# A token, attention and feed-forward tower on eight cores: image 0's tokens by matrix products, evenly dealt slots, and a forward transform split between GpSimd and VectorE

## The chip, the cores and the metric

One Trainium2 chip; the program runs on its 8 cores, each with 4 of the 32 images and with no exchange between them. The time is the device time of the slowest core in microseconds. Engines: TensorE (PE; PEld is its weight load), VectorE (DVE), ScalarE (ACT), GpSimd (POOL), and SyncE (SP), which only issues transfers.

## The reference, cut to what matters

```python
# x: 32 images of 256 x 256
cur = img
for _ in range(3):                              # forward Haar transform
    cur, h, v, d = dwt2(cur); details.append((h, v, d))
rec = cur * sigmoid(cur.reshape(B, -1) @ Wa + ba)[:, :, None]
for (h, v, d), (Wd, bd) in zip(reversed(details), params):
    w = softmax(stack([h, v, d]).reshape(B, -1) @ Wd + bd)
    rec = idwt2(rec, h * w[:, 0], v * w[:, 1], d * w[:, 2])
h = rec                                         # 256 tokens of 256 numbers per image
n = layernorm(h)
k, q, v = n @ Wk, n @ Wq, n @ Wk                # 16 heads of 16; values are the keys
h = h + softmax(q k^T * 256**-0.5) v @ Wo + bo
z = layernorm(h) * gamma_ln + beta_ln
w_q = clip(round(W / (mean|W| + eps)), -1, 1)   # ternary weights
h = h + clip(z * 128 / max|z|, ...) @ w_q * (max|z| * mean|W| / 128)
```

## The kernel before, in words

Every engine has its own instruction list, written out by hand, and engines are tied by semaphores. An engine runs its list in order, so a wait holds up all that is behind it. The four images of a core (0 to 3) come as two pairs, g = 0 and 1. A pair lies in `img[g]`, 64 partitions for each image, each partition with an 8 x 128 block.

**Ramp.** VectorE transforms pair 0 forward (`forward`, three levels), forms ten gate products (`gate_product`, L573), whose sums TensorE makes; `gate_logits`, `gate_values` and ScalarE's `gate_exp` make the gates, and the transform back ends in `back_columns` (L275, L276), which sets `rec_ok`. Four transfers `token_block_in` (L304), two issued by SyncE and two by ScalarE, bring images 0 and 1 into `h1`, with a token per partition and half. Meanwhile VectorE takes pair 1 forward through two levels. `variance1` (L702, L705), GpSimd's `rstd` (L352, L353) and `normalised1` (L713) give the first layer norm. TensorE transposes it (`transposes`, L870) and projects it (`project`, L878): `plain` (L628) copies keys to `kp`, and ScalarE's `queries` and `keys` write `qx` and `kx`, spread by the parity of the head. In TensorE's waits stand `wake` matmuls (L1001) whose result nobody uses; `WARM` counts them. The ramp ends with `LEAD` = 12 pieces of score maxima ahead.

**Pieces, bursts and slots.** A piece (L916) is the score block of one head, whose row maxima VectorE takes (`negm`, L725). `maxima_rows` transposes eight heads' maxima on TensorE, `max_row` copies them to `mT`, and `max_rows` (L298) sends them with SyncE's queue into rows of `qx`, so that the second score product (L937) comes out with the maximum already subtracted; ScalarE takes its exponential (L505) and `values` (L979) multiplies four heads by the values. A slot is the 16 heads, h = 0 to 15, of one image. At each even h TensorE issues a `burst`: two heads' scores and the two pieces `LEAD` heads further on. Without pieces left it issues four heads at once. A piece needs the maxima of the burst before to be done (two banks, `ps_m`), a score the exponentials of the burst before.

Between the bursts stands the rest, by h: `values` of four heads, the next images' transposes and projections (`project_steps`), keys turned to values by token (`keys_by_token`, `evac_values`), and for the image before: `tokens`, `normalise`, the product with Wo (`by_token`, L885) and the residual (`project_out_steps`). For the image two before: `variance2`, `normalised2`, GpSimd's scale and shift, and z's transposes. In slot 0 the second pair's gates are made, ScalarE scales its bands at h = 1, 2, 3 (`gate_scale`), GpSimd does its whole transform back (L269 to L276) and sets `rec_ok`, SyncE brings its tokens, and VectorE takes their statistics at h = 12 and 14. Image 2 is projected in slots 0 and 1, image 3 wholly in slot 1. The ternary weights are made at once at h = 8 of slot 1.

**Tail.** Behind the last slot come the last four heads' values, the last projections, the second norms, the feed-forward products (`feed_forward`, L1092), the clipping and the four outputs.

```python
def score_free(n):
    if n % HC == 0:
        pe.wait_ge(mrow_in[i % 2], 64 * (i // 2) + 32 * (half + 1))
def piece_free(g):
    elif g >= LEAD:
        pe.wait_ge(max_ok, g - 1)
```

## Time and profile before

| | |
|---|---|
| median of 3 runs | 173.91 us (173.77 to 174.03) |
| profiled execution | 174.27 us; span of its slowest core, 6: 172.2 us |
| spans of the cores | 169.7 to 172.2 us; mean granted clock 0.94 to 0.96 |
| busy, share of the span | PE 72%, PEld 49%, DVE 60%, ACT 42%, POOL 16% |
| chain that ended last | PE 48%, DVE 24%, DMA 9%, ACT 8%, issue 6% |
| transfers | 6.40 MB, mean 37 GB/s |

### The profile page before, as it was taken

The page shows a single profiled execution, that of the slowest core. Times are in us where ns is not written, and L with a number is a line of the kernel's source. Part 1 is how long each engine was busy: PE and PEld are TensorE (multiplying, and loading weights), DVE is VectorE, ACT ScalarE, POOL GpSimd, SP SyncE. Part 2 cuts the span into 40 slices and gives each one's busy share as a digit, 9 for nine tenths or more (in the row PEclk, how much of TensorE's full clock was granted, in tenths as well). Part 3 has the DMA queues.
Part 4 walks back from the last instruction along what each step waited for, and adds up shares of the span by engine and source line. Part 5 has one row for each costly group of instructions (what it writes and reads, how often), then busy time and mean ns, then how long its engine had stood idle before and what let it go on. Part 6 is the DMA issues. An engine that isn't in the chain of part 4 may idle for free.

```text
span 172.2 us, 3016 instructions; the slowest of 8 cores (169.7 to 172.2 us)
## 1 busy us (share of the span) xinstructions
PE 123.3 (72%) x1088; PEld 83.5 (49%) x1088; DVE 102.8 (60%) x284; ACT 71.6 (42%) x154; POOL 27.5 (16%) x44
## 2 busy tenths in 40 slices
PE   0001997799946786589969669678789687999890
PEld 0001785566634444246546445345545445577770
DVE  1687997788863424741727625566756453248891
ACT  2000400533747435341865263746364574633250
POOL 5000004000025950250200000001050025001100
PEclk9999999999975569956999999999999999999999
DMA  4997031000000050000000000000000000000015
GB/s 142 221 283 294 3 78 44 0 0 4 2 0 0 6 121 3 2 0 4 2 0 5 0 0 5 1 0 6 0 0 6 0 2 6 0 0 4 0 48 198
DMA packets 4046, 6.40 MB, mean 37 GB/s; under 512 B 512, under 2 KB 2624, under 8 KB 3904
## 3 DMA queue, kind: packets, MB, share of 16 engines
q1 hardware_dynamic: 3488, 5.95, 12.0%
q10 hardware_dynamic: 544, 0.26, 0.7%
q8 instruction: 9, 0.15, 0.4%
q14 instruction: 5, 0.04, 0.1%
HBM read 4.05 MB, written 1.05 MB: 30 GB/s over the span
## 4 chain that ended last, share of the span: by engine, by line
PE 48%; DVE 24%; DMA 9%; ACT 8%; issue 6%; SPq 1%; POOL 1%; DVEq 0%; ACTq 0%
PE ps_s L937 20%; DVE negm L725 13%; DMA gw<-gate_w 6%; PE ps_o L979 5%; PE ps_a L878 5%; DVE prob L573 3%; PE ps_a L870 2%; DMA h<-img 2%; PE ps_m L916 2%; PE ps_m L1092 2%; ACT prob L505 2%; PE ps_b L885 2%; ACT qx L405 2%; ACT kx L430 1%; PE ps_a L893 1%
## 5 line engine op out<-in xcount | busy, mean ns | idle before, releaser
L725 DVE TENSOR_REDUCE negm<-ps_m 128x2 f32<-128x512 f32 x58 | 38.0, 687 | 43.1 <-PE ps_m L916 41.4
L505 ACT ACTIVATE prob<-ps_s 128x512 f32<-128x512 f32 x58 | 32.6, 597 | 45.7 <-PE ps_s L937 40.7
L937 PE MATMUL ps_s<-qx,kx 32*128 32x256 f32 x232 | 36.2, 430 | 21.1 <-DVE negm L725 14.5
L937 PEld LDWEIGHTS ps_s<-qx,kx 32*128 32x128 f32 x232 | 23.5, 203 | 30.8 <-ACT prob L505 16.4
L916 PE MATMUL ps_m<-kp,qx 32*128 32x256 f32 x232 | 36.2, 433 | 1.1 <-ACT qx L405 0.8
L916 PEld LDWEIGHTS ps_m<-kp,qx 32*128 32x128 f32 x232 | 21.9, 203 | 1.9 <-issue 1.9
L979 PE MATMUL ps_o<-prob,vaug 128*32 128x256 f32 x256 | 18.4, 408 | 0.0
L1001 PE MATMUL ps_s<-w_attn,ident 128*128 128x256 f32 x40 | 11.6, 452 | 2.5 <-DVE gate L603 2.3
L878 PE MATMUL ps_a<-xnT,w_attn 128*128 128x256 f32 x32 | 9.9, 457 | 2.7 <-ACT attT L405 1.4
L997 PE MATMUL ps_o<-gpart,blk 128*128 128x10 f32 x4 | 0.9, 289 | 14.6 <-DVE gpart L573 14.6
L1001 PEld LDWEIGHTS ps_s<-w_attn,ident 128*128 128x128 f32 x40 | 9.0, 232 | 4.5 <-issue 2.4
L979 PEld LDWEIGHTS ps_o<-prob,vaug 128*32 128x32 f32 x256 | 6.9, 113 | 8.2 <-issue 5.6
L363 POOL TENSOR_SCALAR rs<-mv 128x2 f32<-128x2 f32 x4 | 0.8, 193 | 55.2 <-DVE mv L757 55.2
L878 PEld LDWEIGHTS ps_a<-xnT,w_attn 128*128 128x128 f32 x32 | 6.8, 225 | 5.4 <-issue 1.8
L573 DVE CUSTOM_DVE_ANT_0 prob<-coef,gw 128x48 f32<-128x48 f32 (+3 forms) x20 | 8.4, 470 | 0.5 <-DMA gw<-gate_w 0.4
L878 PE MATMUL ps_b<-xnT,w_attn 128*128 128x256 f32 x32 | 8.0, 389 | 0.0
L997 PEld LDWEIGHTS ps_o<-gpart,blk 128*128 128x128 f32 x4 | 0.9, 250 | 14.7 <-issue 14.6
L405 ACT ACTIVATE qx<-ps_b,parity 128x512 f32<-128x512 f32 (+1 forms) x10 | 5.5, 600 | 5.6 <-PE ps_b L878 5.6
L405 ACT ACTIVATE oT<-ps_o 128x256 f32<-128x256 f32 x16 | 6.3, 391 | 3.1 <-PE ps_o L979 3.1
L405 ACT ACTIVATE xnT<-ps_a 128x512 f32<-128x512 f32 x3 | 1.8, 604 | 12.7 <-PE ps_a L870 12.7
L430 ACT ACTIVATE kx<-ps_a,parity 128x512 f32<-128x512 f32 (+1 forms) x10 | 6.4, 692 | 0.9 <-DVE kp L628 0.8
L878 PEld LDWEIGHTS ps_b<-xnT,w_attn 128*128 128x128 f32 x32 | 5.8, 190 | 1.7 <-issue 1.0
(156 smaller groups left out, 203.1 us busy)
## 6 DMA issues: line engine op xcount, KB each, us to landing
gw<-gate_w SPq DMA_DIRECT2D x1, 1152.0 KB, 10.1
img<-x SPq DMA_DIRECT2D x2, 512.0 KB, 8.3
out<-prob SPq DMA_DIRECT2D x4, 256.0 KB, 2.1
h<-img SPq DMA_DIRECT2D x6, 128.0 KB, 2.8
w_attn<-attn_w SPq DMA_DIRECT2D x1, 512.0 KB, 12.4
w_ffn<-ffn_w SPq DMA_DIRECT2D x1, 512.0 KB, 12.4
w_rows<-rows SPq DMA_DIRECT2D x1, 384.0 KB, 13.6
gw<-gate_w SPq DMA_DIRECT2D x1, 368.0 KB, 6.6
```

The source lines that it names most:

```text
L405: return act.activation(to, from_, ACT.Copy, scale=scale)
L430: last = act.activation(kx[:, i, here, odd], ps[:, 0:size * T].rearrange("p (f t) -> p f t", f=size), ACT.Identity, bias=parity[:, 1 - odd ...
L505: act.activation(flat(prob[:, h % 8]), score_bank(H * i + h)[:], ACT.Exp, scale=SCALE).then_inc(exp_ok, 1)
L573: done = dve.tensor_tensor_reduce(out=junk[:, start:start + size], in0=data, in1=gw[:, start:start + size], scale=1.0, scalar=0.0, op0=ALU ...
L725: dve.tensor_reduce(negm[:, i % 2, half, :, n % HC], scores, AX.X, ALU.max, negate=True).then_inc(max_ok, 1)
L870: last = pe.transpose(ps[:, e * T + c * P:e * T + (c + 1) * P], tile[:, c, e * P:(e + 1) * P], ident[:])
L878: last = pe.matmul(ps[:, here], w_attn[:, 1 - side, e, f * P:(f + 1) * P], xnT[:, i % 2, e], start=(e == 0), stop=(e == EC - 1))
L885: last = pe.matmul(ps[:, c * E:(c + 1) * E], tileT[:, e, c * P:(c + 1) * P], w[:, e], start=(e == 0), stop=(e == EC - 1))
L916: done = pe.matmul(piece_bank(g)[:, c * T:(c + 1) * T], qx[rows, i, half, odd, c * P:(c + 1) * P], kp[rows, i, half], start=True, stop=True)
L937: done = pe.matmul(score_bank(n)[:, c * T:(c + 1) * T], kx[rows, i, half, odd, c * P:(c + 1) * P], qx[rows, i, half, odd], start=True, sto ...
L979: last = pe.matmul(ps_o[j * 2 * D:(j + 1) * 2 * D, 0:T], vaug[:, i, c, HC * (quad // 2) + 2 * j + quad % 2], prob[:, (4 * quad + j) % 8, c ...
L1001: pe.matmul(ps[:, 0:E], ident[:], w_attn[:, 0, 0], start=True, stop=True)
```

## The change

- Image 0's tokens are made by TensorE: `tokens_by_rows` multiplies the 32 rows of each half of its transform by matrices of zeros and ones (`spread`), 8 matmuls into two PSUM banks, behind the wake-ups. VectorE takes statistics and the norm from PSUM in four parts; ScalarE copies the tokens to `h1`. Image 1 still comes by two transfers, one on SyncE's queue and one on ScalarE's. The last step back of pair 0 is done in two halves (`rec_part`).
- GpSimd does level 0 of the second pair's forward transform, with image 0's `rstd` between its first and last two passes; VectorE does levels 1 and 2 behind both norms.
- `LEAD` is 8. Only image 0 is projected in the ramp. The rows of the maxima travel in quarters of four heads (`QUADS`), one transfer each instead of two for eight; the whole count stays 16. Keys and queries are projected, copied and spread by halves for every image; `keys` reads `kp` instead of PSUM.
- Each slot has the same order. TensorE, behind the burst at h: 0: values of the image before (heads 12 to 15), keys by token, transposes of the next image; 2: first half of the next image's keys, tokens, maxima rows; 4: values, first half of the queries; 6: tokens, second half of the keys, maxima rows; 8: values, transposes of the heads; 10: Wo, z's transposes, maxima rows; 12: values, Wo; 14: second half of the queries, maxima rows. In slot 0 what has no image before is missing: the second pair's gate sums stand at h = 0 and five wake-ups at h = 0, 8, 10, 12 (`WARM_SLOT`).
- ScalarE takes the gate exponential at h = 3 of slot 0 and scales the second pair's bands at h = 5, 7 and 9. SyncE issues image 2's tokens ahead of image 1's first maxima rows, and image 3's behind them.
- VectorE: second pair's gate logits at h = 1, gate values at h = 3, the next image's key copies at h = 3 and 7, statistics of images 2 and 3 at h = 11 and 13; ternary weights in three portions (h = 5, 9, 11 of slot 1); residual and second statistics both at h = 15.
- In slot 3 the last 8 heads go as two bursts of four; z of image 1 is transposed in it and no longer in the tail.

The diff's core; the slots' order is told above:

```diff
-LEAD = 12
+LEAD = 8
+QUADS = H // 4
+FOURS = H * (NI - 1) + 8
 LAST_ORDER = (2, 0, 3, 1)
-WARM = (9, 8, 2)
+WARM = (9, 7, 5)
+WARM_SLOT = {0: 1, 8: 1, 10: 2, 12: 1}
...
-                for i in range(GI):
-                    rstd(i)
+                pool.wait_ge(x_in[1], 16)
+                pool.wait_ge(rec_part, 2)
+                cur, half, even, odd, bands = haar_views(1, 0)
+                pool.tensor_tensor(half[:, 0], cur[:, :, 0], cur[:, :, 1], ALU.add)
+                seq.link(pool.tensor_tensor(half[:, 1], cur[:, :, 0], cur[:, :, 1], ALU.subtract))
+                rstd(0)
+                pool.tensor_tensor(bands[:, 0::2], even, odd, ALU.add)
+                pool.tensor_tensor(bands[:, 1::2], even, odd, ALU.subtract).then_inc(fwd_done, 1)
+                rstd(1)
...
-                act.wait_ge(rec_ok, 1)
-                for i in range(GI):
-                    token_block_in(act, 0, i, 1)
+                act.wait_ge(rec_part, 2)
+                token_block_in(act, 0, 1, 1)
+                act.wait_ge(xn_ok, 1)
+                for b in range(CB):
+                    last = copy(h1[:, 0, :, b * CW:(b + 1) * CW], tokens_0[b])
+                last.then_inc(tok_ok, 1)
                 evac_xnT(0, ps_a)
...
+                    if h == 5:
...
+                        if t.s == 0:
+                            gate_scale(1, 2)
+                    if h == 7:
...
+                        if t.s == 0:
+                            gate_scale(1, 1)
...
+                    if h == 9:
...
+                        if t.s == 0:
+                            gate_scale(1, 0)
...
-                back_columns(dve, 0, 0).then_inc(rec_ok, 1)
-                dve.wait_ge(x_in[1], 16)
-                link(forward(dve, seq, 1, 0))
+                cur, half, even, odd, bands = haar_views(0, 0)
+                n = RB * CW // 4
+                for part in (slice(0, n), slice(n, 2 * n)):
+                    dve.tensor_tensor(cur[:, part, 0], half[:, 0, part], half[:, 1, part], ALU.add)
+                    last = dve.tensor_tensor(cur[:, part, 1], half[:, 0, part], half[:, 1, part], ALU.subtract)
+                    last.then_inc(rec_part, 1)
+                dve.wait_ge(rec_part, 2)
+                variance1_first()
+                normalised1_first()
+                variance1(1)
+                normalised1(1)
+                dve.wait_ge(fwd_done, 1)
                 link(forward(dve, seq, 1, 1))
-                variance1(0)
-                variance1(1)
-                normalised1(0)
-                normalised1(1)
                 link(forward(dve, seq, 1, 2))
                 dve.wait_ge(gprod, 1)
                 for n in (9, 6, 7, 8, 3, 4, 5):
                     gate_product(1, n)
                 plain(0, 0, ps_a)
                 gate_product(1, 0)
+                gate_product(1, 1)
                 for g in range(4):
                     piece(g)
-                gate_product(1, 1)
                 plain(0, 1, ps_a)
-                for g in range(4, 8):
+                for g in range(4, LEAD):
                     piece(g)
-                plain(1, 0, ps_a)
                 gate_product(1, 2, last=True)
-                for g in range(8, LEAD):
-                    piece(g)
-                gate_logits(1)
...
+            def variance1_first():
+                dve.wait_ge(tok_ps, 1)
+                for b in range(CB):
+                    for c in range(QC):
+                        last = dve.bn_stats(bn0[:, c, b], tokens_0[b][:, c])
+                link(last)
+                for c in range(QC):
+                    last = dve.bn_aggr(mv1[:, 0, c], bn0[:, c])
+                last.then_inc(var1_ok, 1)
+            def normalised1_first():
+                dve.wait_ge(rstd1_ok, 1)
+                for b in range(CB):
+                    for c in range(QC):
+                        last = dve.tensor_scalar(xn[:, 0, c, b * CW:(b + 1) * CW], tokens_0[b][:, c], mv1[:, 0, c, 0:1],
+                                                 rstd1[:, 0, c:c + 1], ALU.subtract, ALU.mult)
+                last.then_inc(xn_ok, 1)
...
+                    if h == 11:
+                        if t.s == 0:
+                            variance1(2)
+                        if t.s == 1:
+                            ternary_copies()
+                    if h == 13:
+                        if t.s == 0:
+                            variance1(3)
+                        if t.s == 1:
+                            normalised1(3)
+                    if h == 15:
+                        if t.s == 0:
+                            normalised1(2)
...
+            def tokens_by_rows():
+                rows_per = IP // CB
+                for r in range(RB // QC):
+                    if r % 2 == 0:
+                        pe.wait_ge(rec_part, r // 2 + 1)
+                    for b in range(CB):
+                        rows = slice(b * rows_per, (b + 1) * rows_per)
+                        last = pe.matmul((ps_c, ps_s[1])[b][:, 0:T], spread[rows, r], img[0][rows, r * T:(r + 1) * T],
+                                         start=(r == 0), stop=(r == RB // QC - 1))
+                last.then_inc(tok_ps, 1)
             def ramp():
                 gate_sums(0)
                 pe.wait_ge(attn_w_in, 16)
                 pe.wait_ge(gate_ok, 1)
                 wake(WARM[0])
-                pe.wait_ge(rec_ok, 1)
                 wake(WARM[1])
-                pe.wait_ge(var1_ok, 1)
+                tokens_by_rows()
                 wake(WARM[2])
                 pe.wait_ge(xn_ok, 1)
                 transposes(ps_a, xn[:, 0]).then_inc(xnT_ps, 1)
...
                 project(0, 0, 0, ps_a)
                 project(0, 0, 1, ps_b)
                 pe.wait_ge(xn_ok, 2)
+                pe.wait_ge(tok_ok, 1)
                 transposes(ps_s[1], xn[:, 1]).then_inc(xnT_ps, 1)
                 first_pieces(0)
                 pe.wait_ge(glog_ok, 1)
                 wake(1, ps_o)
-                pe.wait_ge(kx_ok, 1)
+                pe.wait_ge(kp_ok, 1)
                 project(0, 1, 0, ps_a)
                 pe.wait_ge(qx_ok, 1)
                 project(0, 1, 1, ps_b)
+                wake(1, ps_o)
+                pe.wait_ge(xnT_ok, 2)
+                maxima_rows(0, 0, ps_s[1])
                 first_pieces(4)
                 wake(1, ps_o)
-                pe.wait_ge(kx_ok, 2)
-                pe.wait_ge(xnT_ok, 2)
-                for f in range(EC):
-                    project(1, f, 0, ps_a)
-                maxima_rows(0, 0, ps_s[1])
-                first_pieces(8)
-                pe.wait_ge(qx_ok, 2)
-                for f in range(EC):
-                    project(1, f, 1, ps_b)
-                gate_sums(1)
-                pe.wait_ge(kx_ok, 3)
-                keys_by_token(0)
+                pe.wait_ge(mT_ok, 1)
+                maxima_rows(0, 1, ps_s[1])
+                wake(2, ps_o)
                 pe.wait_ge(max_ok, LEAD)
-                pe.wait_ge(mT_ok, 1)
+                pe.wait_ge(mT_ok, 2)
...
             tokens(i, 1, ps_b, [1])
-            pe.wait_ge(zb_ok, i - 1)
-            transposes(ps_y[2], z[:, i % 2]).then_inc(zT_ps, 1)
             for c in range(QC):
```

## Rows read from the trace of the kernel before

**Rows 1.** Slots 0 to 3, tail: busy PE, PEld, DVE, ACT, POOL; PEclk, DMA, GB/s.
```profile
46.10:79.90 33.80, 23.83 (x202) 14.19 (x202) 14.83 (x39) 15.19 (x38) 13.20 (x19) 0.70 0.08 17
79.90:110.00 30.10, 24.27 (x253) 15.97 (x252) 16.45 (x34) 17.00 (x34) 1.28 (x1) 1.00 0.01 2
110.00:133.30 23.30, 18.30 (x228) 11.54 (x228) 14.16 (x31) 11.63 (x25) 3.44 (x4) 1.00 0.01 2
133.30:152.50 19.20, 15.94 (x179) 10.04 (x178) 7.39 (x21) 11.00 (x23) 3.44 (x4) 1.00 0.01 2
152.50:172.20 19.70, 14.76 (x99) 11.75 (x98) 14.04 (x34) 5.88 (x12) 1.78 (x4) 1.00 0.15 54
```

**Rows 2.** TensorE in order of time, image 2's slot: start, duration, what, count.
```profile
115.28 0.48 PE L937 MATMUL ps_s<-qx,kx 32*128 32x256 f32 x2 [0.51 <-DVE negm L725]
...
117.94 0.48 PE L937 MATMUL ps_s<-qx,kx 32*128 32x256 f32 x2 [0.76 <-DVE negm L725]
...
119.01 1.07 PE L979 MATMUL ps_o<-prob,vaug 128*32 128x256 f32 x16
...
120.01 0.66 PE L987 MATMUL ps_b<-ident,oT 128*128 128x128 f32 x4
...
121.28 0.48 PE L937 MATMUL ps_s<-qx,kx 32*128 32x256 f32 x2
```

**Rows 3.** The same burst cycle on ScalarE and VectorE.
```profile
116.42 1.08 ACT L505 ACTIVATE prob<-ps_s 128x512 f32<-128x512 f32 x2 [1.19 <-PE ps_s L937]
...
116.50 1.29 DVE L725 TENSOR_REDUCE negm<-ps_m 128x2 f32<-128x512 f32 x2 [0.42 <-PE ps_m L916]
```

**Rows 4.** Wake-up matmuls (L1001) alone, in two stretches of the ramp.
```profile
17.50:22.40 4.90, 4.87 (x12) 3.98 (x13) 1.00 0.00 0
22.40:27.40 5.00, 4.99 (x24) 4.05 (x22) 1.00 0.48 105
```

**Rows 5.** VectorE in order of time, the ramp.
```profile
21.86 0.69 DVE L276 TENSOR_TENSOR img<-sd 128x512 f32<-128x512 f32 x1
...
26.49 0.75 DVE L702 BATCH_NORM_STATS2 bn<-h 128x6 f32<-128x256 f32 x2 [0.36 <-DMA h<-img]
...
28.66 0.73 DVE L713 TENSOR_SCALAR xn<-h,mv,rstd 128x256 f32<-128x256 f32 x2 [0.22 <-POOL rstd L353]
...
32.31 0.42 DVE L628 COPY kp<-ps_a 128x256 f32<-128x256 f32 x1
```

**Rows 6.** TensorE in order of time, from image 0's transposes to the second burst.
```profile
29.45 0.66 PE L870 MATMUL ps_a<-ident,xn 128*128 128x128 f32 x4 [0.74 <-DVE xn L713]
...
46.10 0.48 PE L937 MATMUL ps_s<-qx,kx 32*128 32x256 f32 x2 [0.32 <-DVE negm L725]
...
49.72 0.80 PE L937 MATMUL ps_s<-qx,kx 32*128 32x256 f32 x2 [2.47 <-DVE negm L725]
```

**Rows 7.** Groups by line and shape: busy us, mean ns of one.
```profile
L573 DVE CUSTOM_DVE_ANT_0 prob<-coef,gw 128x768 f32<-128x768 f32 x6 | 5.6, 952 | 0.4 <-DMA gw<-gate_w 0.4
...
L353 POOL TENSOR_TENSOR rstd<-ve,minus_half 128x2 f32<-128x2 f32 x4 | 2.9, 718 | 0.3
...
L269 POOL TENSOR_TENSOR sd<-coef 128x512 f32<-128x512 f32 x1 | 1.3, 1262 | 0.1
```

**Rows 8.** ScalarE, GpSimd and SyncE in slot 0, the second pair's way to its tokens.
```profile
53.48 1.29 ACT L405 ACTIVATE coef<-coef,gate 128x256 f32<-128x256 f32 x3
...
55.15 1.26 POOL L269 TENSOR_TENSOR sd<-coef 128x512 f32<-128x512 f32 x1
...
60.24 2.70 SPq L304 DMA_DIRECT2D h<-img  x4
...
h<-img SPq DMA_DIRECT2D x4, 128.0 KB, 2.7
```

**Rows 9.** TensorE: eight projection instructions of slot 1.
```profile
101.52 1.96 PE L878 MATMUL ps_a<-xnT,w_attn 128*128 128x256 f32 x8 [1.38 <-ACT attT L405]
```

**Rows 10.** A stretch of slot 0, columns as in group 1.
```profile
49.70:63.40 13.70, 11.27 (x84) 6.84 (x88) 4.40 (x8) 6.00 (x16) 10.11 (x14) 0.51 0.12 24
```

More of the change, by code:

```diff
@@ L178, in build @@
         mT_ok = sem("mT_ok")
-        mrow_in = [sem(f"mrow_in{b}") for b in range(2)]
+        mrow_in = [sem(f"mrow_in{q}") for q in range(QUADS)]
         sc_ps = sem("sc_ps")
@@ new lines, in slot, with evac_attT @@
+                    if h == 13 and t.has(1):
+                        evac_oT(i, 2)
+                        keys(i + 1, 1)
+                    if h == 15:
+                        if t.has(1):
+                            queries(i + 1, 1, ps_b)
+                            max_row(i + 1, 1, ps_c)
+                        else:
+                            evac_oT(i, 2)
+            def evac_attT(i):
+                act.wait_ge(attT_ps, i + 1)
+                copy(flat(attT[:]), ps_a[:]).then_inc(attT_ok, 1)
@@ L721, in piece @@
                 dve.wait_ge(msc_ps, g + 1)
[L722 to L723 removed]
+                if i >= 2 and g % 4 == 0:
+                    dve.wait_ge(mT_ps, quads_done(i - 2, n % H // 4))
                 scores = piece_bank(g)[:].rearrange("p (c t) -> p c t", c=QC)
@@ new lines, in slot @@
+                        burst(i, h)
+                    if h == 0:
+                        if t.has(-1):
+                            values(i - 1, 3)
+                        else:
+                            gate_sums(1)
+                        pe.wait_ge(kp_ok, halves_done(i, 1))
+                        if t.has(-2):
+                            pe.wait_ge(h2_ok, i - 1)
+                        keys_by_token(i)
+                        if t.has(-1) and t.has(1):
+                            pe.wait_ge(mT_ok, quads_done(i, 1))
+                            pe.wait_ge(xn_ok, i + 2)
+                            transposes(ps_c, xn[:, (i + 1) % 2]).then_inc(xnT_ps, 1)
@@ new lines, in slot @@
+                    if h in WARM_SLOT and t.s == 0:
+                        pe.wait_ge(v_ok, 1)
+                        wake(WARM_SLOT[h], ps_a)
+                    if h == 8 and not t.has(1):
+                        pe.wait_ge(attT_ok, i)
+                        pe.wait_ge(att_ok, 2 * i)
+                        for c in range(QC):
+                            last = by_token(ps_b, attT, wo, c)
+                        last.then_inc(proj_ps, 1)
+                        values(i, 1)
+                        pe.wait_ge(zb_ok, i - 1)
+                        transposes(ps_a, z[:, (i - 2) % 2]).then_inc(zT_ps, 1)
@@ L1085, in feed_forward, with heads_by_column @@
+                    if h == 12 and not t.has(1):
+                        pe.wait_ge(zT_ok, i - 1)
+                        tokens(i, 0, ps_a)
+                        values(i, 2)
+                        for c in range(QC):
+                            feed_forward(0, c)
+            def heads_by_column(i):
+                pe.wait_ge(att_ok, 2 * (i + 1))
+                transposes(ps_a, att).then_inc(attT_ps, 1)
             def feed_forward(i, c):
```

422 lines of the change are left out of this document (204 added, 218 removed).

## The prediction, made before the changed kernel was seen

> **What bounds the kernel now.** I read the cores first, then the page's slices, the chain that ended last, and the timeline of each engine on the slowest core. Five stretches come out of this [rows 1]. The ramp ends at 46.10, when the first burst of scores starts [rows 6]; slots 0 to 3 take 33.8, 30.1, 23.3 and 19.2 us, and the tail 19.7. No engine is full: in slots 0 and 1 TensorE is busy 23.8 and 24.3 us, VectorE 14.8 and 16.5 [rows 1].
>
> A burst is a loop through three engines. It starts at 115.28, the exponentials follow at 116.42, the maxima at 116.50 for 1.29 us, and the next burst waits for those maxima: 117.94, so 2.66 us [rows 2, 3]. TensorE issues a burst in 1.07 us (117.94 to 119.01) and then has 1.6 us free. The values behind it take 1.00, tokens and keys together 1.27, and such a burst lasts 3.34, their sum, because TensorE is full [rows 2]. So a burst costs the greater of 2.66 and TensorE's sum, and the distribution matters: slot 1 carries projections of image 3 as well, while slot 2 has none.
>
> The end of the ramp is VectorE's: it copies keys at 32.31 after image 0's statistics and the gate products [rows 5].
>
> **The ramp, worked out.** Image 0's tokens no longer go through a DMA. Reconstruction ends at 22.55 and statistics start at 26.49 [rows 5]; products could shorten these 3.9 us. But in the new order all 9+7 wake-ups stand ahead of the products, with no wait between. Each wake-up is two instructions. Until 22.4 us the stretch shows 12 instructions in 4.87 us (one reaches over the edge), 0.43 each; after it 24 in 4.99, 0.21 each [rows 4]. PEclk is 1.00 in both, but the paces are a factor of two apart, so I take the durations. From 17.53, 32 instructions are 11 at the slow pace and 21 at the other: about 26.9. The products are 16 instructions in two row groups, 8 steps of 0.215 plus a drain: tokens at 28.8, after the DMA's time.
>
> From there, on VectorE: four statistics of 128 elements and the aggregates 1.5 us (the old 256-element pair took 0.75 [rows 5]; I add for the extra two and PSUM); scale on GpSimd 1.1 (power 0.72 [rows 7]); normalising in four parts 1.0: 32.4. The old transposes ran at 29.45 [rows 6]. Then image 1's statistics end at 33.4, but its scale is queued on GpSimd behind two passes of 1.26 [rows 7] that start only after image 0's scale, at 31.4: the scale is out at 34.9. Normalising 0.8, the two short forward levels 1.7, seven gate products 1.4: the first key copy starts at 38.8, against 32.31 [rows 5]. Two gate products (0.9 each [rows 7]) now stand before the first maxima: 40.9; four maxima 2.4; second key copy 43.8; four pieces 1.2; four maxima to 47.5; their rows through TensorE and ScalarE 1.2: the first burst at 48.7. The bounds are 43.6, if the products ran at 22.7, and 50.1. In the new order TensorE idles from about 36.3 to 39.2; before, an idle 2.47 us ended in a burst whose first pair took 0.80 instead of 0.48 [rows 6]. So I take the lower level here, which stretches pieces and projections by 1.4 us, and the later value: **50.1, +4.0**. LEAD 8 instead of 12 is what keeps this from being worse: four pieces, and image 1's projections, are no longer in the ramp.
>
> GpSimd's four long passes take 5.0 us; on VectorE a pass is 0.69 [rows 5, 7]. The Trainium skill (GPSIMD Engine Reference, section Engine selection) gives two-input elementwise work to VectorE, with GpSimd about twice as slow; the trace agrees, 1.26 against 0.69. By its choice the passes would run in VectorE's idle time before 28.8, and image 1's scale would come about 0.5 us earlier.
>
> **Slot 0: -1.2.** Counting from the first burst, each with its exponentials from +1.14 and maxima from +1.22: second burst at 2.65, third at 5.45 (the row transposes of four maxima now need this burst's own maxima, so such a burst is 2.66+0.22). Gate values come at 6.6. ScalarE scales the smallest bands behind h=5, at 10.3, the middle ones behind h=7, at 12.6, the large ones behind h=9: 1.29 us [rows 8], to 16.4. GpSimd needs four passes of 1.26, to 21.5; SyncE issues two blocks 0.7 apart, and a block lands 2.7 us after issue [rows 8]: 25.0. VectorE runs in order and asks for them behind h=11, at about 17.3. It waits some 7.5 us. Queued behind are the maxima of h=12 and 13, and TensorE and ScalarE wait for those. Statistics 1.05 and two maxima 1.3: eighth burst at 27.5. After that idle time TensorE is at its lower level: burst 2.15, projection 1.9, rows 0.44: slot 1 at 32.0, +0.6 for what is still slow there. 32.6 against 33.8. Without the wait it would be 23 to 24. Before, the tokens were issued at 60.24, 14.1 us after the first burst [rows 6, 8]; now 21.5.
>
> **Slots 1 and 2: -6.7 and +0.1.** Eight projection instructions take 1.96 [rows 9], so one of four is 0.98 (0.95 in a stream); an output product is of the same form, 0.97. By h: 0: 1.07+1.0 values+0.6 keys+0.6 transposes = 3.27; 2: 2.84 to 2.88; 4: 1.07+1.0+0.95 = 3.02; 6: 2.88; 8: 2.66; 10: 2.88; 12: 1.07+1.0+0.97 = 3.04; 14: 2.88. Sum 23.4, against 30.1 and 23.3 [rows 1]. VectorE's additions per burst are at most 1.7 us, which its free part covers; ScalarE's cover is thinner behind h=7 (rows, then keys 1.0), where exponentials start 0.3 late. If that cover is gone each burst is 0.3 longer, 2.4 per slot. The row transfers have two bursts' time and lie hidden; their count is unchanged, 16, but the issues of the second image's tokens stand among them on SyncE, and those end before the rows are needed.
>
> **Slot 3 and tail: +1.6 and -0.45.** LEAD 8 makes four bursts with pieces and two of four heads. 2.7+2.8+2.7+3.3, then 1.07+1.95+1.0+0.55 = 4.6 and 1.07+0.6+1.0+2.1 = 4.7: 20.8 against 19.2 [rows 1]. From the tail go only z's transposes, about 0.45: 19.25.
>
> **Sum.** +4.0-1.2-6.7+0.1+1.6-0.45 = -2.65: span 169.5. The profiled time was 174.27 for a span of 172.2, 2.1 around it, and the median is 173.91, 0.36 below. From the median: **171.3 us**, own range 169 to 173.3.
>
> **Rivals.**
> *Slower: half clock through slot 0.* Before, 13.7 us of slot 0 showed 0.51 [rows 10], and bursts took 3.6 to 4.9 us. The new ramp has a second idle stretch, 2.3 to 2.6 us, just before the first burst. If the lower level holds over the first four bursts at 1.2 us each, that is +4.8: 176. It decides from 2.65 us on, two or three such bursts. For it: the idle time of 2.47 had this effect. Against: the added wake-ups and keys fill TensorE. The Trainium skill (TensorE: Matmul & The Clock Gate, section What's actually happening) says the throttled level is the default and activity lifts it; rows 4 and 10 agree. Chance 0.18.
> *No smoothing: ScalarE and VectorE, each in order, hold up the even slots.* Then slots 1 and 2 come to 25.8 each, +4.8: 176; half of it gives 173.7. This is the change not doing what it says. For it: 16 heads' exponentials and some 9.3 us of copies per slot (my count from the new order) on one queue. Chance 0.14.
> *Faster: the ramp is not late.* If TensorE reaches its upper level earlier, the 16 wake-ups shrink towards 7 us and tokens come 2.3 earlier, and without the lower level in the ramp 1.4 more: 167.6. Chance 0.16.
> *Faster: the wait for image 2's tokens is short.* The order speaks against it; up to -7: 164. Chance 0.04.
>
> **How the numbers follow.** Forecast 0.48. 0.2% is about what a measurement here can tell from no change: 173.56 to 174.26. Faster is the forecast nearly whole (0.46), both fast rivals (0.20) and a little of the others (0.02): 0.68. Same 0.07, slower 0.25. The range reaches from the late-free ramp, 167, to the slow rivals, 176.
>
> **What would show it.** Tokens' products starting at about 27 right behind the wake-ups; the first key copy near 39; the first burst at 49 to 50; VectorE waiting about 7 us for a DMA in slot 0, behind GpSimd's passes that end 21 to 22 us after the first burst; slots 1 and 2 within 0.5 us of each other near 23.5; slot 3 near 21. It is wrong if slots 1 and 2 differ or exceed 25, if the first burst comes before 46, or if slot 0 lasts under 28 or over 36 us.

## The result, and the profile after

The changed kernel takes 182.19 us (median of 4 runs, 181.82 to 182.5) against 173.84 us: a ratio of 1.048 [1.046, 1.050]. It is 8.3 us slower where 2.6 us less was forecast. The profiled execution took 182.5 us, its slowest core (6) has a span of 180.3.

First the stretches of that core; times answer to [rows 1], columns are the same, with the ramp added.

```profile
0.00:51.02 51.02, 27.09 (x133) 20.42 (x133) 32.57 (x128) 9.52 (x22) 8.80 (x16) 0.96 0.30 85
51.02:88.28 37.26, 27.49 (x220) 16.24 (x219) 15.69 (x43) 17.71 (x44) 13.21 (x19) 0.77 0.08 16
88.28:115.40 27.12, 24.79 (x245) 15.07 (x245) 16.15 (x36) 16.88 (x36) 1.26 (x1) 0.94 0.01 2
115.40:140.88 25.48, 23.64 (x248) 14.84 (x249) 15.10 (x33) 17.45 (x37) 3.44 (x4) 1.00 0.01 2
140.88:162.20 21.32, 18.50 (x204) 11.75 (x204) 10.75 (x28) 12.48 (x26) 4.31 (x6) 1.00 0.01 2
162.20:180.30 18.10, 14.31 (x95) 11.30 (x94) 12.34 (x29) 5.28 (x11) 0.88 (x2) 1.00 0.16 58
```

| stretch | before | forecast | after | missed by |
|---|---|---|---|---|
| ramp | 46.1 | 50.1 | 51.0 | +0.9 |
| slot 0 | 33.8 | 32.6 | 37.3 | +4.7 |
| slot 1 | 30.1 | 23.4 | 27.1 | +3.7 |
| slot 2 | 23.3 | 23.4 | 25.5 | +2.1 |
| slot 3 | 19.2 | 20.8 | 21.3 | +0.5 |
| tail | 19.7 | 19.25 | 18.1 | -1.15 |

The misses add up to the 10.8 us between the forecast span (169.5) and this one. Of the even dealing this much is there: slots 1 and 2 took 30.1 and 23.3 us and now take 27.1 and 25.5, with TensorE busy 24.8 and 23.6 us in them. But they last 3.7 and 2.1 us longer than their sums said, and slot 0 4.7; the ramp is near its forecast.

TensorE in order of time, from the ramp's products to the third burst (bursts are L1025, wake-ups L1089, the row transposes of the maxima L989):

```profile
25.81 1.89 PE L1089 MATMUL ps_s<-w_attn,ident 128*128 128x256 f32 x8
27.63 0.48 PE L1099 MATMUL ps_c<-img,spread 32*128 32x256 f32 x1
...
29.25 0.37 PE L1099 MATMUL ps_s<-img,spread 32*128 32x256 f32 x1
...
40.18 0.59 PE L1006 MATMUL ps_m<-kp,qx 32*128 32x256 f32 x2 [2.82 <-DVE kp L677]
...
49.70 0.38 PE L989 MATMUL ps_s<-ident,negm 128*4 128x128 f32 x2 [2.02 <-DVE negm L796]
...
51.02 0.80 PE L1025 MATMUL ps_s<-qx,kx 32*128 32x256 f32 x2
...
53.48 1.09 PE L982 MATMUL ps_a<-ident,kp 128*128 128x128 f32 x4
...
56.47 0.80 PE L1025 MATMUL ps_s<-qx,kx 32*128 32x256 f32 x2
...
58.49 2.08 PE L968 MATMUL ps_b<-xnT,w_attn 128*128 128x256 f32 x4
...
60.92 0.48 PE L1025 MATMUL ps_s<-qx,kx 32*128 32x256 f32 x2
```

The products stand right behind the wake-ups, at 27.63. TensorE then idles 2.82 us for the first key copy and 2.02 us for the last maxima. Behind each of them work runs at half pace: the first pair of a burst takes 0.80 us instead of 0.48, four projection instructions 2.08 instead of 1.13. The first burst lasts 5.45 us (to 56.47), the second 4.45.

The other cores of this execution have the same two idle times (2.82 to 2.86 and 1.99 to 2.02 us), but not all have the same bursts. Cores 0, 1, 3, 5 and 6 lose both first bursts to the half pace and core 7 the first alone (4.48 us). Cores 2 and 4 lose none; on core 4 the two last 3.48 and 3.24 us:

```profile
50.24 0.48 PE L1025 MATMUL ps_s<-qx,kx 32*128 32x256 f32 x2
...
53.72 0.49 PE L1025 MATMUL ps_s<-qx,kx 32*128 32x256 f32 x2
...
56.96 0.48 PE L1025 MATMUL ps_s<-qx,kx 32*128 32x256 f32 x2 [0.17 <-issue]
```

Even so the spans of cores 2 and 4 are 174.8 and 174.4 us, some 5 above the forecast: the clock in the first bursts is only one of the causes.

Then the stall of slot 0, on all engines:

```profile
71.79 1.27 POOL L273 TENSOR_TENSOR sd<-coef 128x512 f32<-128x512 f32 x1 [1.57 <-ACT coef L430]
...
75.58 1.28 POOL L280 TENSOR_TENSOR img<-sd 128x512 f32<-128x512 f32 x1
...
76.89 1.38 SPq L312 DMA_DIRECT2D h<-img  x2
...
80.38 0.75 DVE L773 BATCH_NORM_STATS2 bn<-h 128x6 f32<-128x256 f32 x2 [7.58 <-DMA h<-img]
...
82.74 0.79 PE L1025 MATMUL ps_s<-qx,kx 32*128 32x256 f32 x2 [5.84 <-DVE negm L796]
...
84.75 2.08 PE L968 MATMUL ps_b<-xnT,w_attn 128*128 128x256 f32 x4
86.62 0.64 PE L989 MATMUL ps_c<-ident,negm 128*4 128x128 f32 x2
88.28 0.80 PE L1025 MATMUL ps_s<-qx,kx 32*128 32x256 f32 x2 [1.02 <-ACT qx L430]
```

VectorE waits 7.58 us for image 2's tokens, behind GpSimd's last pass, which ends 25.8 us after the first burst; the maxima stand behind it, TensorE idles 5.84 us, and the next two bursts (5.54 and 4.67 us) are at half pace again.

Last, a piece of slot 2, where the granted clock is 1.00 throughout; the burst at 121.74 answers to the one at 121.28 in [rows 2].

```profile
114.43 0.38 PE L989 MATMUL ps_c<-ident,negm 128*4 128x128 f32 x2 [0.48 <-DVE negm L796]
115.40 0.49 PE L1025 MATMUL ps_s<-qx,kx 32*128 32x256 f32 x2 [0.59 <-ACT qx L430]
...
121.18 0.38 PE L989 MATMUL ps_c<-ident,negm 128*4 128x128 f32 x2
121.74 0.48 PE L1025 MATMUL ps_s<-qx,kx 32*128 32x256 f32 x2 [0.17 <-issue]
```

From the start of the transposes to the burst are 0.56 us, where I had summed 0.22; at the start of a slot 0.97 us, and the releaser there is ScalarE's query copy. Such bursts last 3.24 to 3.32 and 3.66 us against 2.88 forecast.

Beside the late ramp three theories stand: the clock (half pace after each idle time), the stall for image 2's tokens, and the gap ahead of a burst (waits that TensorE works off, and the query copy). GpSimd's part of the change is one more suspect. Each was taken out alone, then most of them together. A time below is a ratio to the kernel before, times 173.8; the ratio leaves out executions in which cores of a die ran slower, or that took over 1.5% more than the fastest, and where this matters the text gives them too.

### The profile page after: what moved, and what is told of

It reads as the page before. It is cut to its first block, busy times and chain, and to the rows that moved or that the text cites. A ratio compares the mean times of both kernels' runs of the same rounds, so it can differ in the third digit from the quotient of the medians.

```text
span 180.3 us, 3182 instructions; the slowest of 8 cores (174.4 to 180.3 us)
## 1 busy us (share of the span) xinstructions
PE 135.8 (75%) x1140; PEld 89.6 (50%) x1140; DVE 102.6 (57%) x295; ACT 79.3 (44%) x176; POOL 31.9 (18%) x48
## 3 DMA queue, kind: packets, MB, share of 16 engines
HBM read 4.05 MB, written 1.05 MB: 28 GB/s over the span
## 4 chain that ended last, share of the span: by engine, by line
PE 63%; DVE 11%; DMA 7%; issue 6%; POOL 5%; ACT 5%; SPq 1%; DVEq 0%; POOLq 0%
PE ps_s L1025 18%; PE ps_o L1067 8%; DMA gw<-gate_w 6%; PE ps_s L1089 5%; DVE negm L796 5%; PE ps_b L968 4%; PE ps_m L1006 3%; DVE prob L624 2%; PE ps_c L989 2%; PE ps_m L1247 2%; PE ps_a L974 2%; PE ps_c L968 2%; PE ps_a L961 2%; DMA h<-img 2%; PE ps_a L982 2%
## 5 line engine op out<-in xcount | busy, mean ns | idle before, releaser
L525 ACT ACTIVATE prob<-ps_s 128x512 f32<-128x512 f32 x60 | 32.5, 593 | 30.3 <-PE ps_s L1025 29.4
L1025 PE MATMUL ps_s<-qx,kx 32*128 32x256 f32 x240 | 37.8, 434 | 9.7 <-DVE negm L796 5.8
L1006 PE MATMUL ps_m<-kp,qx 32*128 32x256 f32 x240 | 38.5, 443 | 2.8 <-DVE kp L677 2.8
L1025 PEld LDWEIGHTS ps_s<-qx,kx 32*128 32x128 f32 x240 | 23.5, 202 | 19.2 <-issue 18.0
L1089 PE MATMUL ps_s<-w_attn,ident 128*128 128x256 f32 x44 | 12.9, 458 | 2.3 <-DVE gate L654 2.3
L968 PE MATMUL ps_b<-xnT,w_attn 128*128 128x256 f32 x44 | 13.9, 445 | 0.0
L1089 PEld LDWEIGHTS ps_s<-w_attn,ident 128*128 128x128 f32 x44 | 10.1, 236 | 4.5 <-issue 2.7
L989 PE MATMUL ps_c<-ident,negm 128*4 128x128 f32 x28 | 5.8, 291 | 6.3 <-DVE negm L796 6.1
L968 PEld LDWEIGHTS ps_b<-xnT,w_attn 128*128 128x128 f32 x44 | 8.6, 214 | 3.9 <-issue 2.3
L375 POOL TENSOR_TENSOR h<-h,w_rows 128x512 f32<-128x512 f32 x4 | 5.0, 1266 | 26.0 <-DVE xn L784 26.0
L430 ACT ACTIVATE mT<-ps_c 4x256 f32<-4x256 f32 x14 | 5.2, 370 | 8.6 <-PE ps_c L989 8.5
L430 ACT ACTIVATE qx<-ps_b,parity 128x256 f32<-128x256 f32 x10 | 4.2, 470 | 10.1 <-PE ps_b L968 10.1
L450 ACT ACTIVATE kx<-kp,parity 128x256 f32<-128x256 f32 x16 | 8.6, 587 | 0.0
L273 POOL TENSOR_TENSOR sd<-coef 128x32 f32<-128x32 f32 (+2 forms) x3 | 2.0, 659 | 33.4 <-ACT coef L430 33.4
```

What stands on the lines that cost most here:

```text
L375: pool.tensor_tensor(h1[:, i], h1[:, i], bo_v, ALU.add).then_inc(bo_ok, 1)
L430: return act.activation(to, from_, ACT.Copy, scale=scale)
L450: last = act.activation(kx[:, i, f, odd], kp[:, i, f], ACT.Identity, bias=parity[:, 1 - odd:2 - odd], scale=parity[:, odd:odd + 1])
L525: act.activation(flat(prob[:, h % 8]), score_bank(H * i + h)[:], ACT.Exp, scale=SCALE).then_inc(exp_ok, 1)
L968: last = pe.matmul(ps[:, 0:T], w_attn[:, 1 - side, e, f * P:(f + 1) * P], xnT[:, i % 2, e], start=(e == 0), stop=(e == EC - 1))
L989: last = pe.transpose(ps[0:4, c * P:(c + 1) * P], negm[:, i % 2, q // 2, c, 4 * (q % 2):4 * (q % 2) + 4], ident[:])
```

## The experiments

**1. The products between the wake-ups.**
```diff
                 wake(WARM[0])
+                tokens_by_rows()
                 wake(WARM[1])
-                tokens_by_rows()
                 wake(WARM[2])
```

> The changed kernel, with the token products issued behind the first 9 wake-ups instead of behind all 16; the other 7 follow them. Nothing else moves. Theory: the products start at 24.1 us instead of 27.6 and everything behind them on VectorE moves with them, so the first burst comes at 47.5 instead of 51.0 and the time is 3.5 us lower, about 178.7. Rival: the ramp is bound by VectorE's queue and GpSimd's scales, not by the products, and the time falls by less than 0.5 us.

Measured: ratio 1.0135 [1.006, 1.021], 176.1 us: 6.1 under the changed kernel. This is the mean of two executions, 175.21 and 177.18; the other two took 177.85 and 178.01, and the median of all four, 177.5, is 4.7 under. The trace is of the one at 177.85. TensorE of its slowest core, from the first nine wake-ups to the first burst:
```profile
19.39 4.53 PE L1089 MATMUL ps_s<-w_attn,ident 128*128 128x256 f32 x14
23.85 0.48 PE L1099 MATMUL ps_c<-img,spread 32*128 32x256 f32 x1
...
25.77 5.45 PE L1089 MATMUL ps_s<-w_attn,ident 128*128 128x256 f32 x24
...
44.83 0.38 PE L989 MATMUL ps_s<-ident,negm 128*4 128x128 f32 x2 [1.99 <-DVE negm L796]
...
46.00 0.80 PE L1025 MATMUL ps_s<-qx,kx 32*128 32x256 f32 x2
```
The products move forward by 3.8 us (27.63 to 23.85), the first burst by 5.0 (51.02 to 46.00): the pieces that came after the idle time are now at full pace. The idle time ahead of them is 1.63 us here instead of 2.82. So the ramp's +5 came from the seven wake-ups ahead of the products; with these moved it is as long as before (46.1). The first burst's pair still takes 0.80, after an idle 1.99, and the stall of slot 0 is as it was (a burst of 8.57 us). The part of the 6.1 us beyond the 5.0 isn't the edit's: which cores run their bursts at half pace differs from one execution to the next.

**2. The statistics of images 2 and 3 one burst later**, behind h = 15 instead of ahead of the maxima of h = 12 to 14.
```diff
 # VectorE, behind the maxima of h = 11, 13:
-                        if t.s == 0:
-                            variance1(2)
...
-                        if t.s == 0:
-                            variance1(3)
...
 # behind h = 15:
                         if t.s == 0:
+                            variance1(2)
+                            variance1(3)
                             normalised1(2)
```

> The changed kernel, with VectorE's statistics of images 2 and 3 both moved behind the maxima of h=15 of slot 0, ahead of image 2's norm. Theory: the 7.6 us that VectorE waits behind h=11 for image 2's tokens holds up the maxima of h=12 and 13 and so a burst; moved, the tokens (landed at 80.4 us) are asked for at about 80, only the statistics, the scale and the norm (3.9 us) stand before the next maxima, and TensorE has no long idle time; 5 to 6 us less, about 176.7. Rival: the wait only moves behind h=15 with its cost, 181 or more.

Measured: 1.0112 [1.007, 1.016], 175.7 us, 6.5 under. VectorE of the slowest core (2):
```profile
76.56 0.75 DVE L773 BATCH_NORM_STATS2 bn<-h 128x6 f32<-128x256 f32 x2 [0.90 <-DMA h<-img]
...
79.36 0.75 DVE L773 BATCH_NORM_STATS2 bn<-h 128x6 f32<-128x256 f32 x2 [1.76 <-DMA h<-img]
```
The wait of 7.58 has become 0.90 and 1.76. The transfer isn't issued sooner in the order of the bursts (2.7 us into the seventh, 2.8 before); it is asked for later, with more bursts ahead of it. The 8.6-us burst is gone, and two of 5.57 and 5.31 us remain, the first where the transposes of image 2 wait for VectorE's statistics and norm, the second at half pace. The 6.5 us aren't the stall's alone: on this core the first two bursts happened to run at full pace (3.48 and 3.24 us).

**3. Fewer waits.** The changed kernel works off eight waits ahead of a burst, and ten where a quarter of four heads begins; all the bursts right behind row transposes are of this second kind. Here a burst of two heads asks for the last maximum and the last exponential only, and for keys and queries once per half image: two waits in place of eight, and in place of ten four, or six at the start of a half.
```diff
-                pe.wait_ge(kp_ok, halves_done(i, half))
-                pe.wait_ge(qx_ok, halves_done(i, half))
-                if 4 <= g < LEAD:
+                if g % HC == 0:
+                    pe.wait_ge(kp_ok, halves_done(i, half))
+                    pe.wait_ge(qx_ok, halves_done(i, half))
+                if 4 <= g < LEAD and g % 4 == 3:
...
-                elif g >= LEAD:
+                elif g >= LEAD and g % 2:
                     pe.wait_ge(max_ok, g - 1)
```
and the same for `exp_ok` in `score_free`.

> The changed kernel, with waits on TensorE left out that a later wait of the same burst, or an earlier one on the same counter, already covers: a burst has 2 waits in place of 8. Theory: 0.56 us pass from a transpose of maxima rows (0.22 us of work) to the next burst because TensorE's queue works through 8 waits one by one behind a wait that has only just ended; 0.3 us less for each of some 12 such bursts, about 178.5. Rival: the gap is the array changing from a product over 128 rows to products over 32 rows, or the waits are hidden: the same time within 0.5 us.

Measured: 1.0254 [1.020, 1.030], 178.15 us, 4.05 under. TensorE in slot 2:
```profile
117.90 0.38 PE L989 MATMUL ps_c<-ident,negm 128*4 128x128 f32 x2
118.21 0.48 PE L1027 MATMUL ps_s<-qx,kx 32*128 32x256 f32 x2
```
This burst has four waits instead of ten, and the gap of 0.56 is 0.31; a burst with row transposes goes from 3.24 to 3.00, the last of a slot from 3.66 to 3.33. From the first burst to the start of the last that is 3.1 us (106.6 to 103.5); the rest of the 4.05 isn't found in the bursts. The expected rival, that the gap is TensorE changing from one shape of product to the other, is out for the 0.25 us that went; for the 0.31 that stay it is open.

**4. Queries of the next slot earlier.** The projection to queries and its copy go from h = 14, 15 to h = 12, 13; keys and the output projection take their places.
```diff
 # TensorE
                     if h == 12 and t.has(1):
                         values(i, 2)
-                        if t.has(-1):
-                            by_token(ps_a, attT, wo, 1).then_inc(proj_ps, 1)
-                    if h == 14 and t.has(1):
                         pe.wait_ge(kp_ok, halves_done(i + 1, 1))
...
                         project(i + 1, 1, 1, ps_b)
+                    if h == 14 and t.has(1):
+                        if t.has(-1):
+                            by_token(ps_a, attT, wo, 1).then_inc(proj_ps, 1)
 # ScalarE: queries(i + 1, 1) at h = 13, keys(i + 1, 1) at h = 15
```

> The changed kernel, with the second half of the next image's queries projected at h=12 and copied at h=13, and the second half of the product with Wo at h=14 and of the keys' copies at h=15. Theory: the first burst of slots 1, 2 and 3 waits for ScalarE's query copies made behind h=15, because its pieces already belong to the second half of the heads; 0.6 to 1.0 us less at each of three slot starts, about 180. Rival: ScalarE is as late at h=13 and 15 with the copies exchanged, and the time stays within 0.5 us.

Measured: 1.0352 [1.032, 1.039], 180.0 us, 2.2 under. The last burst of slots 1 and 2 goes from 3.66 to 3.24. From the first burst to the start of the last the slowest core is 1.6 us shorter (106.6 to 105.0); the other 0.6 isn't found there.

**5. TensorE kept awake in the ramp**, with dummy matmuls in the two idle stretches: six ahead of the first pieces, and five instead of one behind the second ones.
```diff
+                wake(6, ps_o)
                 first_pieces(0)
...
                 first_pieces(4)
-                wake(1, ps_o)
+                wake(5, ps_o)
```

> The changed kernel, with 6 wake-ups more in TensorE's idle time ahead of the first pieces (3.4 us wide) and 4 more behind the second pieces (2.0 us idle). Theory: the idle times of the ramp are why the granted clock is 0.50 over the first two bursts, which last 5.45 and 4.45 us instead of 3.1 and 3.2; filled, the clock stays at 1.00 and the time falls by 3 to 4 us on the cores that were affected, about 178.7. Rival: the added matmuls delay pieces or rows by as much, or the clock falls elsewhere: within 1 us of 182.2.

Measured: 1.0243 [1.021, 1.028], 177.9 us, 4.3 under. The first burst starts at 48.81 instead of 51.02, and the first two last 3.49 and 3.24 us instead of 5.45 and 4.45: 3.2 us of slot 0 were the clock's. All eight cores have these two bursts at 3.48 or 3.49 and 3.23 or 3.24 us, where six of eight had lost at least one in the changed kernel. Two windows of the slowest core, in the columns of [rows 1], the first bursts and the two behind the stall, which this kernel keeps:
```profile
48.81:62.50 13.69, 11.48 (x117) 7.18 (x120) 7.86 (x24) 7.97 (x22) 0.92 (x4) 1.00 0.01 2
77.34:88.00 10.66, 9.64 (x65) 5.64 (x65) 3.98 (x10) 3.64 (x8) 2.19 (x3) 0.54 0.01 3
```
The granted clock is 1.00 in the one and 0.54 in the other. The changed kernel shows 0.63 over 50.0 to 63.7. Nothing else was edited, so filling the idle time in front removes the half pace. The idle time alone doesn't fix it: cores 2 and 4 of the changed kernel had the same idle times and kept the pace.

**6. The whole forward transform on VectorE** (GpSimd only computes the reciprocal roots).
```diff
-                pool.tensor_tensor(half[:, 0], cur[:, :, 0], cur[:, :, 1], ALU.add)
...
+                dve.wait_ge(x_in[1], 16)
+                link(forward(dve, seq, 1, 0))
                 variance1_first()
```

> The changed kernel, with the four long passes of the second pair's forward transform back on VectorE, in the 6.8 us in which it waits for the token products, and GpSimd doing only the two scales. Theory: image 1's scale no longer stands behind two GpSimd passes, so it is out 0.7 to 1.0 us earlier; VectorE's passes are done before the products land; 0.5 to 1 us less, about 181.5. Rival: GpSimd's share is what the ramp gains from, and its loss costs the 2.6 us of the passes: 184.8.

Measured: 1.0393 [1.030, 1.049], 181.65 us median against 182.19: the intervals of the two overlap. VectorE has room for it:
```profile
22.63 0.69 DVE L266 TENSOR_TENSOR sd<-img 128x512 f32<-128x512 f32 x1
...
24.57 0.68 DVE L269 TENSOR_TENSOR coef<-sd 128x512 f32<-128x512 f32 x1
29.27 0.50 DVE L750 BATCH_NORM_STATS2 bn<-ps_c 128x6 f32<-128x128 f32 x2 [4.01 <-PE ps_s L1093]
```
The four passes fit into the wait for the products with 4.01 us to spare. The first burst comes at 49.7 us in both, as a mean of the eight cores. GpSimd's part neither costs nor saves what can be measured.

**7. Edits 1 to 4 together.**

> The changed kernel with all four edits of the first runs: products behind 9 wake-ups, late statistics, fewer waits, queries early. Theory: four separate terms of the 182.2, which add (6.1, 6.7, 3.9 and 2.2 us as measured one by one, the first with 3.5 of its own and a share of the clock's): 164 to 167. Rival: they hide one another, the best of them alone giving most: 172 or more.

Measured: 0.9616 [0.956, 0.967], 167.1 us (four executions, 165.7 to 167.55). The four alone were worth 6.1, 6.5, 4.05 and 2.2, in sum 18.9; together they give 15.1. That they hide one another doesn't follow, since the single values are too large by what their own texts say: 4.7 for the first, if all its executions count, and 3.1 and 1.6 in the traces of the third and fourth. The eight cores of the one profiled execution (160.3 to 165.3 us) show what is left. SyncE's issue of the third and fourth token block and VectorE's statistics, first on core 4 (165.3 us), then on core 5 (160.3 us):
```profile
70.17 1.28 SPq L312 DMA_DIRECT2D h<-img  x2
...
75.45 0.75 DVE L773 BATCH_NORM_STATS2 bn<-h 128x6 f32<-128x256 f32 x2 [2.78 <-DMA h<-img]
```
```profile
69.70 1.27 SPq L312 DMA_DIRECT2D h<-img  x2
...
73.08 0.75 DVE L773 BATCH_NORM_STATS2 bn<-h 128x6 f32<-128x256 f32 x2 [0.91 <-DMA h<-img]
```
From issue to statistics are 5.3 us on core 4 and 3.4 on core 5. On cores 1, 4 and 6 that transfer is late (4.8 to 5.3 us); their burst there takes 5.8 to 6.4 us instead of 4.6, and the next one 4.4 to 5.3 instead of 3.0, with its pairs at half pace (core 4):
```profile
77.26 0.82 PE L959 MATMUL ps_c<-ident,xn 128*128 128x128 f32 x4 [2.43 <-DVE xn L784]
78.45 0.79 PE L1025 MATMUL ps_s<-qx,kx 32*128 32x256 f32 x2 [0.38 <-DVE negm L796]
```
On cores 0 and 2 the transfer is in time, but their first two bursts are at half pace (5.45 and 4.37 us on core 0, 3.48 and 2.99 on core 5); cores 3 and 6 lose the first one (4.93 and 4.92). Cores 5 and 7 have neither; core 5 has a granted clock of 1.00. The kernel's time is that of the slowest core, so a handicap that falls on some of them counts in full.

**8. The same, with nine wake-ups more in the ramp** (`wake(5, ps_o)` ahead of `first_pieces(0)`, and five instead of one behind `first_pieces(4)`).

> The kernel with the four edits, and 5 wake-ups more ahead of the first pieces and 4 more behind the second ones. Theory: with the ramp's idle times filled the clock stays up into slot 0: 2 to 3 us under the kernel with the four edits. Rival: it is up already there or falls later in slot 0: within 0.7 us of it.

Measured: 0.9448 [0.939, 0.951], 164.2 us, 2.9 under run 7: it beats both kernels. This is the mean of 163.61 and 164.6. The other two executions took 167.27 and 167.72, each with a single core far behind (165.1 and 165.6 us, clock 0.98 and 0.97) and the other seven at 159.9 to 162.6; no trace of them is kept. The median of all four is 165.9, against 166.8 in run 7, so the gain lies between 0.8 and 2.9 us. In the execution of the trace all eight cores show a clock of 0.99 or 1.00. Its ramp and slots 0 and 1, same columns as in [rows 1]:
```profile
0.00:45.99 45.99, 28.91 (x151) 22.60 (x151) 32.51 (x128) 9.53 (x22) 8.80 (x16) 1.00 0.33 94
45.99:72.24 26.25, 21.20 (x220) 12.79 (x219) 13.50 (x34) 17.18 (x43) 10.11 (x14) 1.00 0.07 14
72.24:98.07 25.83, 23.29 (x245) 14.27 (x245) 17.87 (x45) 16.81 (x38) 4.44 (x6) 1.00 0.04 10
```
The ramp is as long as before (46.1), and slot 0 takes 26.25 us instead of 37.26. The eight spans lie between 160.5 and 161.5 us, next to core 5 of run 7: in this execution no core has the half pace in its first bursts. The late transfer doesn't occur in it either (3.3 to 3.5 us on all cores); whether the wake-ups have to do with that, and which of the two came back in the two long executions, no run settles.

**9. The kernel before with fewer waits** (the edit of run 3 in its own code).

> The kernel before with the same thinning of TensorE's waits that was worth about 4 us in the changed kernel. If TensorE works the waits off only where it comes to a burst without time in hand (the changed kernel has the second maxima's transposes right ahead of each burst), the kernel before, whose gap from those transposes to the burst was 0.22 us, has nothing to give: within 0.3 us of itself, 173.6 to 174.1. If the waits cost their time ahead of any burst, 24 bursts by 0.1 us or more come off: 171.5 or less.

Measured: 0.9969 [0.995, 0.999], 173.3 us. It gains 0.5 us, between the two expectations, and an eighth of what the changed kernel gained. So nearly all of the gain belongs to the new order. There the row transposes ahead of a burst start 0.14 us behind VectorE's last maxima (those end at 121.04, the transposes stand at 121.18), and the burst is next. In the kernel before the maxima are done 1.4 us ahead of the transposes, and an output product stands between these and the burst (first the changed kernel, then the kernel before):
```profile
119.75 1.29 DVE L796 TENSOR_REDUCE negm<-ps_m 128x2 f32<-128x512 f32 x2 [1.19 <-PE ps_m L1006]
```
```profile
125.45 1.29 DVE L725 TENSOR_REDUCE negm<-ps_m 128x2 f32<-128x512 f32 x2 [1.02 <-PE ps_m L916]
...
128.11 0.38 PE L900 MATMUL ps_c<-ident,negm 128*8 128x128 f32 x2
128.33 1.03 PE L885 MATMUL ps_b<-w_ffn,attT 128*128 128x256 f32 x4
129.69 0.48 PE L937 MATMUL ps_s<-qx,kx 32*128 32x256 f32 x2 [0.33 <-DVE negm L725]
```
That the waits are free where TensorE's queue has time to work them off ahead is read from this and not tested by itself.

**10. and 11. The fastest variant with the forward transform on VectorE; and with ScalarE's scalings of the second pair earlier** (h = 4, 4, 5 instead of 5, 7, 9).

> The fastest variant so far (four edits and ten wake-ups more), with the four long passes of the second pair's first band back on VectorE, ahead of its statistics. They are 2.6 us there, inside a wait of 3.7 us for the products; on GpSimd they end 0.1 us after the second token statistic asks for its reciprocal root. If GpSimd's share of the change is hidden either way: within 0.3 us of the variant with GpSimd (164.3 in its undisturbed runs). If GpSimd's passes hold back the tokens, up to 0.6 us faster; if VectorE lacks the cover, up to 1 us slower.

> The same fastest variant with ScalarE's three gated scalings of the second pair moved from h = 5, 7 and 9 of slot 0 to h = 4, 4 and 5, so that the second pair's tokens land some 5 us sooner. In that variant VectorE waits only 0.2 and 0.9 us for them. If those tokens are no longer what bounds slot 0: within 0.3 us of 164.3. If their lateness still costs what the waits show, 0.5 to 1 us faster; if the scalings in a row (1.3 and twice 0.5 us) hold up the exponentials of h = 4, up to 1 us slower.

Measured: 0.9418 [0.939, 0.945] and 0.9419 [0.940, 0.944], both 163.7 us, inside the interval of run 8 (they ran on another occasion, so 0.5 us is no difference). All eleven executions of the two lie between 163.1 and 164.9 us; none has the long core of run 8. Neither moves the time by what this comparison can tell: GpSimd's part is hidden here too, and image 2's tokens no longer bound slot 0. In run 11 they are issued from 63.2 on instead of 68.9 in run 10, and the burst behind the statistics still lasts 4.7 us in both. What bounds it is now the statistics and the norm on VectorE itself, by the order of the rows; no run shortened them.

## Why the prediction was wrong

**Ramp (+4.0 forecast, +4.9 measured): right in mechanism, and 0.9 us short.** Products were to start at 26.9 and started at 27.63; the first key copy at 38.8 was at 39.29; the first burst at 50.1 was at 51.02. Run 1 confirms that the wake-ups ahead of the products are the cause. The halved pace showed there as forecast. The lower bound of 43.6 doesn't follow from its terms: products at 22.7 instead of 26.9 make the first burst 4.2 us earlier than 48.7, which is 44.5.

**Slot 0 (-1.2 forecast, +3.5 measured): the sum failed at its first two bursts.** I took 2.65 and 2.80 us for them, at full clock, though I had put the lower level into the ramp just before. They lasted 9.90 us in all. Run 5 has them at 6.73, so 3.2 us are the clock's. The other 1.3 are 0.84 in the first burst, where I left the keys' transposes and the wait for ScalarE's copy of values out of the sum, and 0.44 in the second, which has row transposes (see slots 1 and 2). This is the step that failed most. I had it as a rival, "half clock through slot 0", with a chance of 0.18 and a condition too strict (four bursts by 1.2 each). It was two bursts by 1.6 on most cores, and the sum should have carried it, since the slowest core sets the time: [rows 6] show a 2.47-us idle time followed by the same 0.80-us pair, and the forecast put two such idle times ahead of the first burst. The Trainium skill (TensorE: Matmul & The Clock Gate, section What's actually happening) calls the throttled level the default, which activity lifts. Run 5, where dummy matmuls alone change 0.63 to 1.00, agrees.

**The wait for image 2's tokens: right** (7.5 forecast, 7.58 measured). That it is right to 0.1 us is in part luck: counted from the first burst it began at 21.8 us instead of 17.3 and ended at 29.4 instead of 25.0, both late by what the first two bursts had lost. The eighth burst came 31.7 us after the first instead of 27.5, which is nearly the same loss (4.45). The half pace behind the stall was foreseen for one burst; it lasted over two, and the second, 4.67 us instead of 3.27, fell into slot 1; on cores 2, 4 and 7 it was at full pace (3.10).

**Slots 1 and 2 (-6.7 and +0.1 forecast, -3.0 and +2.2 measured): the even dealing worked, the term of a burst was too small.** Bursts without row transposes and at full clock came as summed: 2.66 and 2.67 us against 2.66, 3.13 and 3.14 against 3.02. The terms that missed:
- Row transposes to burst: 0.22 us each, measured 0.56. A burst with them is 0.4 us longer than forecast, and three per slot are 1.2 us. I read 0.22 as the transposes' own time and took the waits between them and the burst for nothing. Run 3 takes 0.25 us of each gap away, 3.1 us in all; run 9 gains only 0.5 in the old order.
- The last burst of a slot: 2.88, measured 3.66. The query copy that the next burst needs wasn't in the chain I drew. By run 4 it is worth 0.4 us per slot, beside the same waits.
- 1.4 us of slot 1 are the clock behind the stall.

These are 3.4 us of slot 1's 3.7 and 2.0 of slot 2's 2.1. The rival "ScalarE and VectorE, each in order, hold up the even slots" gave 25.8 for a slot, near the 27.1 and 25.5 measured, but only the query copy is of its kind; waits and clock are not. The slow rivals stood side by side, each at 176; here the half clock and the long slots came together, and the time went past the range.

**Slot 3 (+1.6, measured +2.1) and tail (-0.45, measured -1.6): right in sign, the tail not in size.** VectorE's last instruction of the tail ends 0.45 us sooner than before, counted from the tail's start, which is the forecast for z's transposes. The other 1.15 us lie behind that instruction, up to the end of the span (3.6 us before, 2.5 now), where only the outputs are still to land. Why they are shorter is open.

**GpSimd's part** was forecast at about 0.5 us against the change. Run 6 gives a difference of 0.5 us between medians, inside its error, run 10 none.

## What to carry to other kernels

When a forecast puts an idle time of TensorE ahead of its work, carry the lower pace into the bursts that follow. If only some of the cores lose it, it still belongs in the sum and not among the rivals, as the slowest core sets the time. Read every copy and every wait that a burst needs, not only the last one of the kernel before: a wait that was hidden by another engine's time comes to light when its neighbour is made faster or moved right in front of it. An edit that is slower as a whole can hold a version that is faster: here three moves in the order, fewer waits and nine dummy matmuls turned +4.8% into -5.5%.

## What was not expected of the hardware

- A series of semaphore waits that are nearly all satisfied is not free. Ahead of a burst right behind row transposes, ten of them cost 0.25 us more than four (gap 0.56 against 0.31, run 3); in the old order the same thinning gave 0.5 us over the whole kernel (run 9).
- Two idle times of 2.82 and 2.02 us in the ramp were followed by two bursts at half pace on five cores, by one on core 7 and by none on cores 2 and 4, in one execution. The burst behind the stall (5.84 us idle) was at half pace on all eight cores, the one behind that on five.
- The same transfer of two token blocks took 3.4 us from issue to VectorE's statistics on five cores and 4.8 to 5.3 us on three, in one execution (run 7).
